# Local attention: exponent bias taken straight from a minimum, and the key, value and turning steps put in other units

### Which function is being tuned?

```python
def _L0_attn_b_ref(x, wq, wk, wv, wo):      # x is the layer norm of the stream
    B, S, _ = x.shape                        # 4, 512
    G = N_Q_HEADS // N_KV_HEADS              # 32 query heads, 8 key heads, HEAD_DIM 128
    sm_scale = HEAD_DIM ** (-0.5)
    q, k, v = x @ wq, x @ wk, x @ wv         # split into heads
    q, k = _rope(q, pos), _rope(k, pos)
    scores = jnp.einsum('bqhgd,bshd->bhgqs', qg, k) * sm_scale
    allowed = (j <= i) & (j > i - SLIDING_WINDOW)          # window of 128
    scores = jnp.where(allowed, scores, neg)
    attn = jax.nn.softmax(scores, axis=-1)
    out = jnp.einsum('bhgqs,bshd->bqhgd', attn, v)
    return out @ wo
```

### What does the change do?

The mask now has large positive values outside the window, keys get their rotary products with the opposite sign, and both rotary tables carry the square root of the scale. The scores are thus negated and already scaled; their minimum is the bias of the exponential, so the operation that multiplied the maximum by the negative scale is gone. The exponential of each quarter waits for that quarter's minimum alone. The rotary multiplications become scalar_tensor_tensor. K moves from units 2 and 6 to 1 and 5, V from 3 and 7 to 2 and 6, N stays in 3 and 7. The splitting of the output weights moves from units 0 to 3 to units 1 to 4, and on ScalarE to a place ahead of the rotary copies.

```diff
-SM_SCALE = HD ** -0.5
+ROPE_SCALE = HD ** -0.25
-BELOW_ALL = -3.0e38
+ABOVE_ALL = 3.0e38
...
-            steps = {0: [("Q", 2)], 1: [("Q", 3)], 2: [("Q", 4), ("K", 1)], 3: [("Q", 5), ("V", 1), ("N", 1)],
-                     4: [("Q", 6)], 5: [("Q", 7)], 6: [("Q", 8), ("K", 2)], 7: [("Q", 9), ("V", 2), ("N", 2)]}[u]
+            steps = {0: [("Q", 2)], 1: [("Q", 3), ("K", 1)], 2: [("Q", 4), ("V", 1)], 3: [("Q", 5), ("N", 1)],
+                     4: [("Q", 6)], 5: [("Q", 7), ("K", 2)], 6: [("Q", 8), ("V", 2)], 7: [("Q", 9), ("N", 2)]}[u]
...
-            def find_max(it, n):
+            def find_min(it, n):
                 e.wait_ge(s_full, it * UNITS + n + 1)
                 e.memset(nothing[:, :], 0.0)
                 for t in range(ST):
                     k = slice(P if t == 0 else 0, 2 * P)
-                    e.tensor_tensor_reduce(probs[:, n % 2, t, k], scores[:, t, k], mask[:, k], 1.0, BELOW_ALL,
-                                           ALU.add, ALU.max, top[:, n % 2, t:t + 1]).then_inc(s_max, 1)
-                e.wait_ge(s_max, (it * UNITS + n + 1) * ST)
-                e.tensor_scalar(bias[:, n % 2], top[:, n % 2], -SM_SCALE, None, ALU.mult).then_inc(bias_ready, 1)
+                    e.tensor_tensor_reduce(probs[:, n % 2, t, k], scores[:, t, k], mask[:, k], 1.0, ABOVE_ALL,
+                                           ALU.add, ALU.min, bias[:, n % 2, t:t + 1]).then_inc(s_max, 1)
...
-                e.tensor_tensor(ra[:, slot], ring[k][:, :], cos[:, :], ALU.mult)
+                sign = 1.0 if kind == "Q" else -1.0
+                e.scalar_tensor_tensor(ra[:, slot], ring[k][:, :], sign, cos[:, :], ALU.mult, ALU.mult)
...
             def exps(it, n):
-                e.wait_ge(bias_ready, it * UNITS + n + 1)
                 for t in range(ST):
+                    e.wait_ge(s_max, (it * UNITS + n) * ST + t + 1)
                     part = probs[:, n % 2, t, (P if t == 0 else 0):]
-                    e.activation(part, part, ACT.Exp, bias=bias[:, n % 2, t:t + 1], scale=SM_SCALE,
+                    e.activation(part, part, ACT.Exp, bias=bias[:, n % 2, t:t + 1], scale=-1.0,
                                  accum_out=total[:, n % 2, t:t + 1]).then_inc(exp_done, 1)
...
                     e.copy(pth[:, :], pt[:, 0:(2 * ST - 1) * P]).then_inc(pt_high, 1)
+                    if 0 < u <= DT:
+                        split_wo(it, u - 1, first)
...
-                    if u < DT:
-                        split_wo(it, u, first)
...
-                    if u < DT:
-                        cols = slice(u * P, (u + 1) * P)
-                        split("wo", it * DT + u, wol[:, :, cols], wo_raw[:, :, cols], woh[:, :, cols])
+                    if 0 < u <= DT:
+                        cols = slice((u - 1) * P, u * P)
+                        split("wo", it * DT + u - 1, wol[:, :, cols], wo_raw[:, :, cols], woh[:, :, cols])
```

More of the change, by code:

```diff
@@ L1379, in window_attention @@
         probs = sb("probs", [P, 2, ST, 2 * P])
-        top, bias = sb("score_max", [P, 2, ST]), sb("exp_bias", [P, 2, ST])
+        bias = sb("exp_bias", [P, 2, ST])
         cos, sin, mask = sb("cos_table", [P, S]), sb("sin_table", [P, S]), sb("window_mask", [P, 2 * P])
@@ L1409, in window_attention @@
         vt_ready, v_high, v_low = sem("b_v_by_dim"), sem("b_v_high"), sem("b_v_low")
-        s_full, s_max, bias_ready, exp_done, p_ready = (
-            sem(f"b_{n}") for n in ("scores_full", "scores_max", "bias_ready", "exp_done", "probs_ready"))
+        s_full, s_max, exp_done, p_ready = (sem(f"b_{n}") for n in ("scores_full", "scores_max", "exp_done", "probs_ready"))
         pt_full, pt_high, pt_low, pv_done = (sem(f"b_{n}") for n in ("turned_full", "turned_high", "turned_low", "pv_done"))
         o_high, o_low = sem("b_o_high"), sem("b_o_low")
-        proj = [("Q", 2), ("Q", 3), ("Q", 4), ("K", 1), ("Q", 5), ("V", 1), ("N", 1), ("Q", 6), ("Q", 7),
-                ("Q", 8), ("K", 2), ("Q", 9), ("V", 2), ("N", 2)]
+        proj = [("Q", 2), ("Q", 3), ("K", 1), ("Q", 4), ("V", 1), ("Q", 5), ("N", 1), ("Q", 6), ("Q", 7), ("K", 2),
+                ("Q", 8), ("V", 2), ("Q", 9), ("N", 2)]
         ropes = [x for x in proj if x[0] in "QK"]
@@ L1451, in prepare @@
         def prepare(u, last):
-            steps = {0: [("Q", 2)], 1: [("Q", 3)], 2: [("Q", 4), ("K", 1)], 3: [("Q", 5), ("V", 1), ("N", 1)],
-                     4: [("Q", 6)], 5: [("Q", 7)], 6: [("Q", 8), ("K", 2)], 7: [("Q", 9), ("V", 2), ("N", 2)]}[u]
-            return [x for x in steps if not (last and u >= 6)]
+            steps = {0: [("Q", 2)], 1: [("Q", 3), ("K", 1)], 2: [("Q", 4), ("V", 1)], 3: [("Q", 5), ("N", 1)],
+                     4: [("Q", 6)], 5: [("Q", 7), ("K", 2)], 6: [("Q", 8), ("V", 2)], 7: [("Q", 9), ("N", 2)]}[u]
+            return [x for x in steps if not (last and x in FIRST)]
         block = st.enter_context(nc.Block())
@@ L1663, in rope @@
                 e.wait_ge(rope_low, r)
-                e.tensor_tensor(ra[:, slot], ring[k][:, :], cos[:, :], ALU.mult)
-                e.tensor_tensor(rb[0:HALF, slot], ring[k][HALF:, :], sin[HALF:, :], ALU.mult)
-                e.tensor_tensor(rb[HALF:, slot], ring[k][0:HALF, :], sin[0:HALF, :], ALU.mult).then_inc(ring_free[k], 1)
+                sign = 1.0 if kind == "Q" else -1.0
+                upper, lower = slice(0, HALF), slice(HALF, P)
+                e.scalar_tensor_tensor(ra[:, slot], ring[k][:, :], sign, cos[:, :], ALU.mult, ALU.mult)
+                e.scalar_tensor_tensor(rb[upper, slot], ring[k][lower, :], sign, sin[lower, :], ALU.mult, ALU.mult)
+                e.scalar_tensor_tensor(rb[lower, slot], ring[k][upper, :], sign, sin[upper, :], ALU.mult, ALU.mult)\
+                    .then_inc(ring_free[k], 1)
             def low_values(it, n):
@@ L1703, in before @@
                         low_values(it, n)
-                find_max(it, UNITS)
+                find_min(it, UNITS)
                 normalise(it, UNITS, Chain(e, dve_step, pair * (6 + KVH * UNITS) + 6))
@@ L1715, in body @@
                     if more:
-                        find_max(it, u + 1)
+                        find_min(it, u + 1)
                     if not (first and u < GRP):
@@ L1926, in constants @@
     angle = inv_freq[:, None] * np.arange(S, dtype=np.float32)[None, :]
-    cos, sin = np.cos(angle), np.sin(angle)
+    cos, sin = (np.float32(ROPE_SCALE) * f(angle) for f in (np.cos, np.sin))
     q, k = np.arange(P)[:, None], np.arange(P)[None, :]
-    window = np.where(np.concatenate([k > q, k <= q], axis=1), 0.0, -1.0e30).astype(np.float32)
+    window = np.where(np.concatenate([k > q, k <= q], axis=1), 0.0, 1.0e30).astype(np.float32)
     after = np.where(k > q, -1.0e30, 0.0).astype(np.float32)
```

### What did one profiled run look like?

One profiled execution on the slowest core, in us unless ns is written; L12 is line 12 of the kernel. 1 busy time (PEld: TensorE's weight loads), 2 busy tenths in 40 slices (PEclk: granted clock), 3 DMA queues, 4 the chain that ended last, 5 costly groups with the idle time before them and its releaser, 6 DMA issues. The chain is left out here.

```text
span 2987.2 us, 41870 instructions
## 1 busy us (share of the span) xinstructions
PE 2660.2 (89%) x14500; PEld 2053.5 (69%) x14500; DVE 2077.3 (70%) x4138; ACT 1125.2 (38%) x2440; POOL 990.1 (33%) x726
## 2 busy tenths in 40 slices
PE   5788888588899789999999987999999999699899
PEld 3444443376677578888888856888888887477677
DVE  4665553287777577877877847778778876677775
ACT  2354545232221344444444433444444443232221
POOL 2112101262221243444443413444444442352222
PEclk7888999799999999999999998999999999799999
DMA  5334332300000100111100100111001100200000
GB/s 170 86 88 124 87 80 63 123 1 1 1 0 1 58 29 8 35 35 35 35 28 7 36 30 8 36 36 35 28 7 35 35 21 1 111 1 15 14 14 14
DMA packets 114431, 117.52 MB, mean 39 GB/s; under 512 B 7204, under 2 KB 86948, under 8 KB 114276
## 3 DMA queue, kind: packets, MB, share of 16 engines
q1 hardware_dynamic: 113968, 115.77, 12.9%
q10 hardware_dynamic: 340, 0.14, 0.0%
HBM read 92.09 MB, written 22.68 MB: 38 GB/s over the span
## 5 line engine op out<-in xcount | busy, mean ns | idle before, releaser
L1857 POOL TENSOR_TENSOR rope_straight<-rope_straight,rope_crossed 128x512 f32<-128x512 f32 x160 | 206.7, 1292 | 477.3 <-DVE rope_crossed L1666 477.3
L539 POOL TENSOR_TENSOR f_hidden_low<-f_hidden,f_hidden_high 128x512 fp32r<-128x512 f32 x112 | 145.1, 1295 | 531.5 <-ACT f_hidden_high L485 531.5
L1762 ACT ACTIVATE probs<-probs,exp_bias 128x256 f32<-128x256 f32 (+1 forms) x512 | 240.7, 471 | 169.4 <-DVE exp_bias L1648 169.0
L954 DVE TENSOR_REDUCE a_max<-a_work 128x1 f32<-128x384 f32 (+3 forms) x352 | 205.1, 635 | 109.2 <-PE a_work L845 106.4
L1069 ACT ACTIVATE a_probs<-a_scores 128x512 f32<-128x512 f32 x320 | 173.9, 597 | 159.6 <-PE a_scores L867 81.6
L1507 PE MATMUL proj<-y_high,wq_high 128*128 128x512 f32 x512 | 213.1, 416 | 17.0 <-DVE y_low L1636 12.0
L1507 PE MATMUL w_sum<-o_high,wo_high 128*128 128x512 f32 x512 | 204.2, 399 | 7.6 <-DVE xt L1690 4.7
L1507 PE MATMUL proj<-y_low,wq_high 128*128 128x512 f32 x512 | 203.9, 398 | 0.0
L1507 PE MATMUL proj<-y_high,wq_low 128*128 128x512 f32 x512 | 203.6, 398 | 0.0
L1507 PE MATMUL w_sum<-o_high,wo_low 128*128 128x512 f32 x512 | 202.9, 396 | 0.0
L271 PE MATMUL f_hidden_sum<-f_z_high,f_w_high 128*128 128x512 f32 x448 | 189.7, 423 | 14.5 <-DVE f_hidden L392 14.5
(11 more groups left out here) (245 smaller groups left out, 7404.0 us busy)
## 6 DMA issues: line engine op xcount, KB each, us to landing
a_queries<-a_q_stacked SPq DMA_DIRECT2D x16, 1024.0 KB, 6.3
wq_raw<-in_L_attn_b_wq SPq DMA_DIRECT2D x32, 512.0 KB, 3.8
wo_raw<-in_L_attn_b_wo SPq DMA_DIRECT2D x16, 1024.0 KB, 7.0
a_q_stacked<-a_q_part_high SPq DMA_DIRECT2D x32, 256.0 KB
f_w_raw<-in_L_ffn_w SPq DMA_DIRECT2D x14, 512.0 KB, 10.4
f_w_raw<-in_L_ffn_w2t SPq DMA_DIRECT2D x14, 512.0 KB, 11.2
a_q_stacked<-a_q_part_low SPq DMA_DIRECT2D x16, 256.0 KB
wkv_raw<-in_L_attn_b_wk SPq DMA_DIRECT2D x16, 256.0 KB, 6.7
```

Of the source, the lines that this page charges most:

```text
L539: e.tensor_tensor(hl[:, j % 2], hm[:, :], f32(hh[:, j % 2]), ALU.subtract).then_inc(hl_ready, 1)
L954: e.tensor_reduce(mx[:, t % 2, to:to + nh], bank, AX.X, ALU.max).then_inc(work_free[k], 1)
L1762: e.activation(part, part, ACT.Exp, bias=bias[:, n % 2, t:t + 1], scale=SM_SCALE, accum_out=total[:, n % 2, t:t + 1]).then_inc(exp_done, 1)
L1857: e.tensor_tensor(ra[:, slot], ra[:, slot], rb[:, slot], ALU.add).then_inc(roped, 1)
```

### How long did it take before?

| what | before |
|---|---|
| time, median of 3 (lowest, highest) | 2987.91 us (2985.77, 2988.59) |
| the profiled execution's own time | 2989.21 us |
| its span, mean granted TensorE clock | 2987.2 us, 0.946 |
| TensorE matmul busy | 2660.2 us, 89% |
| VectorE busy | 2077.3 us, 70% |
| ScalarE busy | 1125.2 us, 38% |
| GpSimd busy | 990.1 us, 33% |

### Faster or slower?

Faster: a run takes 1.3% less time than it did.

The changed kernel took 2951.07 us (median of 4 runs, 2947.21 to 2951.45), the kernel before 2988.25 us beside it. The ratio is 0.9874, 95% interval 0.9858 to 0.9889: faster by 1.3%, 37 us. The forecast was 2910 us, with 2942 as the upper end of the range. The direction was right and half of the gain is missing.

The account below looks back on a forecast made before the run. TensorE was taken to bound local attention, with holes waiting for probabilities. Saving 5.2 us in each of 16 groups gave 83 us, less a little for collisions about 78, hence 2910 us, range 2890 to 2942.

Parts of the forecast that it names:

- The chain from scores to probabilities: In local attention, the steps from scores to normalised probabilities that TensorE waits for; expected 1.5 to 2 us shorter.
- the holes in units without key or value projection: TensorE's idle time awaiting probabilities, 0.96 us in the unit shown, in four of eight units; matmuls then become the limit.
- The bias operation: VectorE's operation between scores and exponentials, taken to lie on the chain with 1.00 us, which the change removes.
- The normalisation of 2.10 us: VectorE's normalisation while GpSimd split output weights; part of its 2.10 us was to go with the splitting moved.
- GpSimd's full fourth unit: Named with the turning of values in light units as a new collision, for which a little was taken off.
- A group comes to 84.2 us: Four light units at about 9.1 us and four with a projection at about 11.9, against 89.46 before.
- The floor of 8.79 us: Estimated matmul floor of a light unit, from one unit whose hole was nearly closed: 1563.46 - 1554.67.
- The first groups may give somewhat more: First group of each pair: no output projection in four units, chain alone sets the pace; counted among the 16.
- the 21 us counted for the four: The edge groups' share of the forecast gain, which took 5.2 us off each of 16 groups, 83 us in all.
- the 5 us held back for collisions: The little taken off for new collisions, bringing the forecast gain from 83 us to about 78 us.
- The rival, 3010 us: Earlier splitting on ScalarE delays rotary copy and exponentials, light units stall 1.5 us on VectorE; slower had chance 0.04.

### Why the gain came out at half of the forecast

The forecast was 78 us less, 2910 us, with 2942 as its upper end; 37 us went, to 2951.07 us. The main cause: the change moved the splitting of the output weights one unit on, so that in every group's fifth unit GpSimd ran three weight splits nearly end to end (1.29, 2.40 and 1.32 us), beginning just before VectorE normalised the probabilities. VectorE's plain tensor_scalar from SBUF to SBUF is held back when GpSimd is already at work: in the trace before, 62 of the 512 instructions of the normalisation started while a GpSimd operation ran, and each ended 0.08 to 0.15 us behind that operation, while none of the other 450 took over 0.35 us. The four instructions of the fifth unit took 4.59 us where they take 1.08 undisturbed. TensorE, which bounds this stage and turns those probabilities next, sat idle 1.87 us, and in a third of the groups its granted clock then fell to the lower level for a while. With GpSimd made to wait for the normalisation, and nothing else touched, the changed kernel took 2910.34 us instead of 2951.07. With the splits put back in their old units it took 2916.24. With the normalisation in a form that is not held back, and GpSimd untouched, it took 2903.84.

The Trainium skill, page "SBUF — State Buffer", section "Who interferes with whom", says that VectorE and GpSimd share one pair of SBUF ports as an exclusive lock, and that tensor_scalar can enter a mode which takes it, "not the form that also writes out its accumulator". The traces agree with what follows for the two forms, 4.59 us for the plain one against GpSimd's row of splits and 1.55 us for the accumulating one against the same row; the ports themselves no trace shows.

Point by point:

- *The chain from scores to probabilities gets 1.5 to 2 us shorter, and the holes in units without key or value projection close.* Right, outside the fifth unit. The first unit of an inner group fell from 10.37 to 9.13 us, and VectorE's wait before the reciprocal in it from 1.45 to about 0.5 us. The softmax part alone, with all steps in their old places, took 2935.36 us against 2984.24 us beside it.
- *The bias operation costs 1.00 us.* This held as a size, but most of it was not the operation's own work. The same operation took 0.17 us in the 18 units in which GpSimd was between two operations, and over 0.9 us in the other 110; in each of those a GpSimd operation was running when it started, and it ended 0.02 to 0.03 us behind that operation. Like the normalisation it is a tensor_scalar from SBUF to SBUF. Most of it was a wait for GpSimd, as these rows of the kernel before show, VectorE's of two units and then GpSimd's beside the first:

```profile
1503.74 1.00 DVE L1648 TENSOR_SCALAR exp_bias<-score_max 128x4 f32<-128x4 f32 x1
...
1559.16 0.17 DVE L1648 TENSOR_SCALAR exp_bias<-score_max 128x4 f32<-128x4 f32 x1
```

```profile
1503.43 1.29 POOL L1860 TENSOR_TENSOR q_low<-rope_straight,q_high 128x512 fp32r<-128x512 f32 x1 [0.73 <-ACT q_high L1769]
```

- *The normalisation of 2.10 us, beside GpSimd's split of the output weights, gets shorter as that split moves.* It was the right observation, and it came true in part: in the first four units the normalisation went from 2.10, 2.09, 1.99 and 1.08 us to 1.08, 2.00, 1.38 and 1.36 us. The failed step is the next one: I did not draw the consequence for the fifth unit (unit 4), into which the last split moved. "GpSimd's full fourth unit" stood in the forecast as one of several collisions worth 5 us together. It cost 2.2 us in each of 12 inner groups, 1.6 us more in the 4 of them with a low clock (6 us), and 7.7 us in the first groups of the two pairs (82.54 and 81.38 us against 78.10 and 78.10): 26 + 6 + 8 = 40 us, counted against the kernel in which GpSimd waits for the normalisation. The spans of these two traces differ by 37.2 us, since the stretch ahead of the first group took 3 us less in the changed kernel's, with the same code; their medians differ by 40.7.
- *A group comes to 84.2 us.* The terms add up to 84.0 (4 x 9.1 + 4 x 11.9). Without the collision it came to 86.07, in two different kernels. Light units, those without a key or value projection, were put at 9.1 us and took 9.13 to 9.57; those with a projection were put at 11.9 and took 12.2 on average (12.95 and 11.38). That is 1.9 us in each of 12 inner groups, 22 us too hopeful. The floor of 8.79 us had been read between two VectorE operations. From first turn to first turn TensorE itself took 9.18 us in the two units without a wait before, and with GpSimd waiting 9.14 us in units with a query projection alone, 9.56 with the turning of values, 11.94 with the value projection and 12.39 with the key projection; twice each, that is 86.06 us.
- *The first groups may give somewhat more.* They and the last groups gave much more than the 21 us counted for the four: in the kernel with GpSimd waiting, 79.0 us of span went, 12 x (89.46 - 86.07) = 41 of them in inner groups, 34 in the four edge groups and 4 outside all groups. This, and the 5 us held back for collisions, made up for the point before. That the kernel without the collision takes 2910 us, the very number forecast, is thus luck: errors that cancel.
- *The rival, 3010 us, by delays from the earlier splitting on ScalarE and stalls in light units.* It named the right operation, the splitting of the output weights, and the wrong engine. The exponentials were not late; VectorE's next step was.

A second theory of mine, that the units with keys lose 1.4 us because the normalisation stands behind the keys' rotation, fell: with that order turned round the kernel took 2946.03 us, the same within its interval. TensorE's own time for such a unit fell by only 0.5 us, from 12.39 to 11.89, and the lower clock, now in all 12 inner groups, ate it.

What stays open: the form that is held back was shown for tensor_scalar alone. In which order a row of such instructions and a row of GpSimd's get their turns was not tried; the longest of the four in the fifth unit, 2.56 us, starts in the profile 0.02 us ahead of the GpSimd operation that it ended behind. Why the granted clock fell in four inner groups and not in the eight others, with the same 1.87 us of idle time, no run settles. The placement part on the kernel before, without the new softmax, was not run.

### What carries over to other kernels?

Where VectorE has a tensor_scalar from SBUF to SBUF on the critical chain, compare its durations over the whole stage and not just their mean: if one form with one shape takes 1.1 us in some places and 2 or 4.6 in others, look at what GpSimd does in those microseconds, for the profile books this wait as VectorE's busy time. Before work is moved on GpSimd, lay its rows beside VectorE's and ask which instruction it will now overlap. If it can't be moved, a form with an accumulator output that nothing reads can be the cheaper one, although it is longer by itself.

### What did the runs show of the hardware that I had not expected?

- Four tensor_scalar instructions, 1.08 us together, took 4.59 us beside three GpSimd operations of 1.29, 2.40 and 1.32 us with gaps of at most 0.28 us between them, and ended 0.14 us after the third. With an accumulator output they took 1.55 us at the same place.
- Four-column tensor_scalar operations took 0.17 us with GpSimd between two operations (18 of 128) and about 1.0 us with GpSimd at work when they started (110 of 128), and each of the 110 ended 0.02 to 0.03 us behind GpSimd's operation.
- The granted clock fell to the lower level, 1.2 GHz, behind an idle time of TensorE of about 1.9 us, in 4 of 12 inner groups of one kernel, and in all 12 of another whose matmuls differed from it only by when they ran. Turns of 128 columns then stood 0.21 us apart instead of 0.11, and the group took 1.6 us longer.
